# Mamba block and ternary FFN on one core: the row loop gets a hint that names its closing jump

## Chip, cores and metric

The kernel runs on one core of a Trainium2 chip. The metric is the device time of one execution in microseconds (us); lower is better.

## What is computed

Sixteen rows (batch entries) of 512 tokens by 256 features pass one layer: a Mamba block with residual and layer norm, then a gated feed-forward network (FFN) with residual and layer norm. Cut to what matters:

```python
xr = x @ in_w.T; xx, res = split(xr, 2)             # 512 channels each
xx = silu(causal_conv1d(xx, 4 taps) + conv_b)
delta, B, C = split(xx @ xproj_w.T, [16, 32])        # 16 states
delta = softplus(delta @ dt_w.T + dt_b)
state = exp(delta * A) * state + delta * B * xx      # scan over 512 tokens, 512 x 16 states
y = (sum over states of state * C) + xx * D
x = layernorm(x + (y * silu(res)) @ out_w.T)
h = silu(x @ w1 * s1) * (x @ w2 * s2)
h = gelu(h @ h1 * s); h = gelu(h @ h2 * s)
x = layernorm(x + h @ w3 * s)
```

## The kernel before, in words

The rows are pipelined. One iteration `i` of the program handles the state scan of row `i`, the front part (projection, convolution, delta) of row `i+1`, the tail and the first FFN layers of row `i-1`, and the end of the FFN of row `i-2`. An iteration is written out as 64 slots `s`; tables by hand (`T_GATE`, `HALF_AT`, `F_XT` and so on) say in which slot each engine does what. There is no barrier: the engines are tied by semaphores that count up over the whole program, so each engine passes from one iteration to the next by itself.

The scan of a row is 32 pairs of tiles (two tiles of 128 channels by 512 tokens, one state). For a pair, ACT makes `dA` (L630, four tiles ahead) and `dB` (L639), PE transposes `dB` into `scan_ps` (`b_pair`, L387), and DVE runs the recurrence in place (L793) and multiplies by C into one of two buffers `hC` (L803). GpSimd (POOL) then issues a DMA that adds `hC` into `y` (`y_pair`, L972). `hC` has two buffers, so the product of pair p waits (`y_added`, L801) until the addition of pair p-2 has landed; at the start of a row these are the additions of the last two pairs of the row before. In the first slots of a row DVE also waits for ACT's `gate` (L703, used at L884), which needs two products of PE (`in_proj`, L392).

SP loads the FFN weights into `ring` for PE (L322). SP and PE have the loop twice, once in each branch of an `If`; the `Else` branch (`parts` = 1) is the one that runs with these weights.

`main_loop` is called by all five engines. Iterations -1, 0 and 1 are straight code, iterations 2 to 13 are a loop of six passes with two iterations in a pass, and iterations 14 to 17 are straight code. So a jump back to the loop's head stands before rows 4, 6, 8, 10 and 12: five jumps on each engine. Rows 3, 5, 7, 9, 11 and 13 begin in the middle of the loop's body with no jump. Row 2 follows straight code, and row 14 follows the loop's last pass, whose jump is not taken. The steps named in the prediction come in this order in a pass: the pair 31 of the odd row, the jump, then pair 0 of the even row.

Of the kernel before, what the change touches and what calls it, by code (L numbers as in the profile page):

```python
# [36 lines left out]
BATCH, SEQ, DIM = 16, 512, 256  # L37
# [76 lines left out]
def build(nc, x, in_wT, chan, xproj_wT, dt_wT, out_wT, ffn_w, ffn_s, w3_s, ident_in, out):  # L114
# [3 lines left out]
    with ExitStack() as ctx:  # L118
# [135 lines left out]
        def main_loop(eng, iteration, *args):  # L254

            iteration(1, 1, *args)
            with eng.Fori(0, (BATCH - 4) // 2) as j:
                for h in range(2):
                    iteration(2 * j + (2 + h), h, *args)
            for i in range(BATCH - 2, BATCH + 2):  # L260
                iteration(i, i % 2, *args)
# [10 lines left out]
        def _(sp):  # L272
# [98 lines left out]
            with sp.If(general > 0):  # L371
                main_loop(sp, iteration, 2)
            with sp.Else():
                main_loop(sp, iteration, 1)
# [5 lines left out]
        def _(pe):  # L380
# [216 lines left out]
            with pe.If(general > 0):  # L597
                main_loop(pe, iteration, 2)
# [497 lines left out]
```

## Time and profile before

| | us |
|---|---|
| median of 3 runs | 3029.41 |
| lowest and highest run | 3025.27, 3033.98 |
| span of the profiled execution | 3028.2 |
| DVE busy in it | 2531.2 (84%) |
| PE busy | 2526.1 (83%) |
| ACT busy | 2185.9 (72%) |
| POOL busy | 1393.6 (46%) |

The profile gives the profiled execution's time as its span, from the first instruction of the program to the last; the median of the timed runs is 1.2 us above that span. The page's chain of the work that ended last goes back only some 45 us from the end, so for the middle rows one has to read the stretches themselves. In views of a line, a "q" behind an engine's name means its sequencer, the part that waits, branches and issues.

### The profile page before, as it was taken

The page shows a single profiled execution, that of the slowest core. Times are in us where ns is not written, and L with a number is a line of the kernel's source. Part 1 is how long each engine was busy: PE and PEld are TensorE (multiplying, and loading weights), DVE is VectorE, ACT ScalarE, POOL GpSimd, SP SyncE. Part 2 cuts the span into 40 slices and gives each one's busy share as a digit, 9 for nine tenths or more (in the row PEclk, how much of TensorE's full clock was granted, in tenths as well). Part 3 has the DMA queues.
Part 4 walks back from the last instruction along what each step waited for, and adds up shares of the span by engine and source line. Part 5 has one row for each costly group of instructions (what it writes and reads, how often), then busy time and mean ns, then how long its engine had stood idle before and what let it go on. Part 6 is the DMA issues. An engine that isn't in the chain of part 4 may idle for free. (4 is left out here: it accounts for less than half of the span.)

```text
span 3028.2 us, 42165 instructions
## 1 busy us (share of the span) xinstructions
PE 2526.1 (83%) x12290; PEld 1880.9 (62%) x12290; DVE 2531.2 (84%) x2497; ACT 2185.9 (72%) x3335; POOL 1393.6 (46%) x1476
## 2 busy tenths in 40 slices
PE   4245798998989898898989889898988989898888
PEld 1223566675666767576666757666665757667667
DVE  3677988889898888989899888989888898989740
ACT  2777686786868688686868778696877969687721
POOL 0112445554544554454545445354445545445554
PEclk7556899999999999999999999999999999999999
DMA  1897778787888888788888878787787879888943
GB/s 54 266 317 175 170 186 206 185 206 189 199 198 190 202 190 204 187 206 190 200 191 198 204 189 206 192 202 190 187 203 188 208 193 210 201 190 203 226 116 115
DMA packets 230199, 585.55 MB, mean 193 GB/s; under 512 B 26016, under 2 KB 26400, under 8 KB 229808
## 3 DMA queue, kind: packets, MB, share of 16 engines
q0 software_dynamic: 73728, 268.47, 48.4%
q1 hardware_dynamic: 119344, 246.86, 23.3%
q10 hardware_dynamic: 36864, 67.13, 7.8%
q8 instruction: 115, 1.88, 0.3%
q14 instruction: 148, 1.21, 0.1%
HBM read 281.93 MB, written 31.98 MB: 104 GB/s over the span
## 5 line engine op out<-in xcount | busy, mean ns | idle before, releaser
L793 DVE TENSOR_TENSOR_SCAN scan_ps<-dA,scan_ps 128x1024 f32<-128x1024 f32 x512 | 1171.3, 2288 | 150.1 <-PE scan_ps L387 150.0
L972 POOL DMA_DIRECT2D y<-hC x512 | 452.2, 883 | 1225.6 <-DVE hC L803 1166.7
L387 PE MATMUL scan_ps<-ident,dB 128*128 128x128 f32 x4096 | 591.3, 291 | 259.0 <-DVE hC L803 227.1
L639 ACT ACTIVATE dB<-duT,bT 128x512 f32<-128x512 f32 x1024 | 725.0, 712 | 83.2 <-PE scan_ps L387 83.1
L630 ACT ACTIVATE dA<-delta,a_neg 128x512 f32<-128x512 f32 (+1 forms) x1024 | 710.4, 712 | 62.3 <-DVE hC L803 36.8
L387 PEld LDWEIGHTS scan_ps<-ident,dB 128*128 128x128 f32 x4096 | 499.0, 149 | 410.2 <-DVE hC L803 245.8
L803 DVE TENSOR_TENSOR hC<-scan_ps,c_rows_sb 128x1024 f32<-128x1024 f32 x512 | 623.5, 1218 | 96.0 <-DMA y<-hC 89.1
L501 PE MATMUL ffn_ps<-hb_hi,ring 128*128 128x512 f32 x1536 | 655.8, 427 | 43.8 <-POOL hb_lo L1011 25.7
L501 PE MATMUL ffn_ps<-hb_lo,ring 128*128 128x512 f32 x1536 | 612.2, 399 | 0.0
L501 PE MATMUL ffn_ps<-ha_hi,ring 128*128 128x512 f32 x1024 | 436.5, 426 | 4.7 <-POOL ha_lo L1011 4.6
L501 PE MATMUL ffn_ps<-ha_lo,ring 128*128 128x512 f32 x1024 | 402.9, 393 | 0.0
L501 PEld LDWEIGHTS ffn_ps<-hb_hi,ring 128*128 128x128 f32 x1536 | 297.1, 193 | 135.2 <-DVE gate L903 32.2
L1011 POOL TENSOR_TENSOR ha_lo<-x,ha_hi 128x512 fp32r<-128x512 f32 x256 | 328.2, 1282 | 21.2
L501 PEld LDWEIGHTS ffn_ps<-hb_lo,ring 128*128 128x128 f32 x1536 | 296.9, 193 | 60.5 <-issue 7.7
L392 PE MATMUL misc_ps<-out_st,inw 128*128 128x512 f32 x512 | 260.6, 634 | 56.7 <-DVE y L817 42.8
L501 PEld LDWEIGHTS ffn_ps<-ha_hi,ring 128*128 128x128 f32 x1024 | 193.4, 189 | 99.4 <-issue 50.6
L1009 POOL CAST ha_hi<-x 128x512 fp32r<-128x512 f32 x256 | 198.0, 773 | 95.0 <-DVE x L910 66.4
L712 ACT ACTIVATE x<-ffn_ps,fs 128x512 f32<-128x512 f32 x256 | 171.3, 688 | 79.1 <-PE ffn_ps L501 77.7
L501 PEld LDWEIGHTS ffn_ps<-ha_lo,ring 128*128 128x128 f32 x1024 | 193.9, 189 | 46.8 <-issue 11.3
L721 ACT ACTIVATE gate<-ffn_ps,s_half 128x512 f32<-128x512 f32 x128 | 88.2, 689 | 152.4 <-PE ffn_ps L501 152.0
L392 PEld LDWEIGHTS misc_ps<-out_st,inw 128*128 128x128 f32 x512 | 92.6, 198 | 142.4 <-issue 65.7
L1011 POOL TENSOR_TENSOR hb_lo<-x,hb_hi 128x512 fp32r<-128x512 f32 x128 | 172.4, 1347 | 10.7
(89 smaller groups left out, 2975.8 us busy)
## 6 DMA issues: line engine op xcount, KB each, us to landing
y<-hC POOLq DMA_DIRECT2D x512, 512.0 KB, 5.7
ring<-split_weights SPq DMA_DIRECT2D x704, 256.0 KB, 4.3
c_rows_sb<-c_rows ACTq DMA_DIRECT2D x256, 256.0 KB, 3.9
xt<-x_tok SPq DMA_DIRECT2D x32, 512.0 KB, 5.4
x<-ffn_w SPq DMA_DIRECT2D x22, 512.0 KB, 9.9
split_weights<-ha_hi SPq DMA_DIRECT2D x22, 512.0 KB, 5.0
split_weights<-ha_lo SPq DMA_DIRECT2D x22, 512.0 KB, 7.1
out_tok<-out_st SPq DMA_DIRECT2D x16, 512.0 KB, 2.9
```

The source lines that it names most:

```text
L387: mm = nc.tensor.transpose(dst[:, j * P:(j + 1) * P], src(j), ident[:])
L392: mm = nc.tensor.matmul(misc_ps[:], inw[:, k, col * P:(col + 1) * P], xT[:, k, :], start=(k == 0), stop=(k == KD - 1))
L501: mm = nc.tensor.matmul(dst, w, a, start=(first and n == 0), stop=(last and n == len(steps) - 1))
L630: nc.scalar.activation(dA[:, s % DA_RING, s % 2:], delta2[:, par, c, s % 2:], ACT.Exp, scale=a_neg[:, c, n:n + 1]).then_inc(dA_ready, 1)
L639: nc.scalar.activation(dB[:, n % 2, t, :], duT[:, t, :], ACT.Copy, scale=bT2[:, par, t, n:n + 1]).then_inc(dB_ready, 1)
L712: nc.scalar.activation(x32[:, i % X32, :], ffn_ps[(2 * HC + i) % 3][:], ACT.Gelu, scale=fs[:, 2 + i // HC, i % HC:i % HC + 1]).then_inc(ge ...
L721: nc.scalar.activation(gate[:, o % 2, :], ffn_ps[2 * o % 3][:], ACT.Tanh, scale=s1_half[:, o:o + 1]).then_inc(l1_tanh, 1)
L793: nc.vector.tensor_tensor_scan(b, dA[:, a:a + 2, :].rearrange("p a l -> p (a l)"), b, 0.0, ALU.mult, ALU.add).then_inc(scan_done, 1)
L803: nc.vector.tensor_tensor(hC[:, p % 2], scan_ps[:, h:h + 2, :], c_rows[:, n % 2].unsqueeze(1).to_broadcast([P, 2, SEQ]), ALU.mult).then_in ...
L972: pool.dma_start(y2[:, par, c:c + 2, :], hC[:, p % 2], accum_op=ALU.add).then_inc(y_added[p % 2], 16)
L1009: nc.gpsimd.tensor_copy(hi[:, i % HC, :], x32[:, i % X32, :]).then_inc(ffn_hi, 1)
L1011: nc.gpsimd.tensor_tensor(lo[:, i % HC, :], x32[:, i % X32, :], hi[:, i % HC, :].bitcast(F32), ALU.subtract).then_inc(ffn_lo, 1)
```

## The change

```diff
         def main_loop(eng, iteration, *args):
 
             iteration(1, 1, *args)
-            with eng.Fori(0, (BATCH - 4) // 2) as j:
+            with nc.Fori(0, (BATCH - 4) // 2, engines=[eng.engine], hint_back_edge=True) as j:
                 for h in range(2):
                     iteration(2 * j + (2 + h), h, *args)
             for i in range(BATCH - 2, BATCH + 2):
```

The loop, its bounds, its body and its counter stay. With `hint_back_edge=True` one instruction is added as the first of every pass, on each engine: BRANCH_PREFETCH_HINT. [...] It runs six times on each engine. No other instruction is added, removed or moved.

On DVE, at the loop's head, behind the last product of iteration 1 (the branch row ahead of the hint is the step into the loop, the ISA row is the loop counter):

```order
 L803 TENSOR_TENSOR hC<-scan_ps,c_rows_sb 128x1024
 L257 UNCONDITIONAL_BRANCH
+L257 BRANCH_PREFETCH_HINT
 L257 ISA
 L793 SCALAR_TENSOR_TENSOR scan_ps<-dA,scan_ps 128x1024
```

The hint now stands ahead of the counter and of the first scan of each even row. [...]

On PE, at the head of the loop that runs (the second of its two), behind an FFN product of iteration 1:

```order
 L501 MATMUL ffn_ps<-hb_lo,ring 128x512
 L257 UNCONDITIONAL_BRANCH
+L257 BRANCH_PREFETCH_HINT
 L257 ISA
 L387 MATMUL scan_ps<-ident,dB 128x128 x8
```

It stands ahead of the transposes of pair 1. ACT, POOL and SP have the same single row added at the same place.

## Rows read from the trace of the kernel before

**Rows 1.** The page: span, busy time by engine, DMA queues of instruction code.

```profile
span 3028.2 us, 42165 instructions
...
PE 2526.1 (83%) x12290; PEld 1880.9 (62%) x12290; DVE 2531.2 (84%) x2497; ACT 2185.9 (72%) x3335; POOL 1393.6 (46%) x1476
...
q8 instruction: 115, 1.88, 0.3%
q14 instruction: 148, 1.21, 0.1%
```

**Rows 2.** Line 257, whole trace: count, duration ns min/median/max, first and last start.

```profile
L257 PEldq COMPARE_BRANCH  x6: 83/4770/4953, 809.6 to 2555.7; - x6
...
L257 ACTq COMPARE_BRANCH  x6: 44/50/54, 811.1 to 2557.2; - x6
...
L257 DVEq COMPARE_BRANCH  x6: 55/63/63, 812.1 to 2556.4; - x6
```

**Rows 3.** Line 257 around the jump before row 6 (1155 to 1180 us).

```profile
L257 DVEq COMPARE_BRANCH  x1: 63/63/63, 1161.1 to 1161.1; - x1
...
L257 PEldq FUSED_REGOPS  x1: 63/63/63, 1164.7 to 1164.7; - x1
L257 DVEq FUSED_REGOPS  x1: 85/85/85, 1166.3 to 1166.3; - x1
...
L257 ACTq FUSED_REGOPS  x1: 68/68/68, 1166.5 to 1166.5; - x1
...
L257 SPq COMPARE_BRANCH  x1: 45/45/45, 1171.8 to 1171.8; - x1
L257 SPq FUSED_REGOPS  x1: 59/59/59, 1172.1 to 1172.1; - x1
```

**Rows 4.** Timeline at that jump: start, duration, instruction, idle before and its ender.

```profile
1160.98 1.23 DVE L803 TENSOR_TENSOR hC<-scan_ps,c_rows_sb 128x1024 f32<-128x1024 f32 x1 [0.95 <-DMA y<-hC]
...
1164.85 1.09 PE L387 MATMUL scan_ps<-ident,dB 128*128 128x128 f32 x8 [1.75 <-issue]
...
1166.52 2.30 DVE L793 TENSOR_TENSOR_SCAN scan_ps<-dA,scan_ps 128x1024 f32<-128x1024 f32 x1 [4.31 <-PE scan_ps L387]
...
1172.31 1.23 DVE L803 TENSOR_TENSOR hC<-scan_ps,c_rows_sb 128x1024 f32<-128x1024 f32 x1
1174.69 0.69 DVE L884 SCALAR_TENSOR_TENSOR gate<-gate,misc_ps 128x512 f32<-128x512 f32 x1 [1.16 <-ACT gate L703]
```

**Rows 5.** DVE's timeline: product of pair 1 in rows 7 and 14.

```profile
1347.73 1.23 DVE L803 TENSOR_TENSOR hC<-scan_ps,c_rows_sb 128x1024 f32<-128x1024 f32 x1 [3.79 <-DMA y<-hC]
...
2566.01 1.22 DVE L803 TENSOR_TENSOR hC<-scan_ps,c_rows_sb 128x1024 f32<-128x1024 f32 x1 [1.91 <-DMA y<-hC]
```

**Rows 6.** DMA queues of instruction code, in 1163:1166, 1160.3:1161.7 and 1161.7:1163 us.

```profile
q14 instruction: 3, 0.02, 1.9%
...
q8 instruction: 1, 0.02, 4.4%
...
q8 instruction: 1, 0.02, 6.3%
```

**Rows 7.** DVE by stretch, scan 31 to next row's scan 12: length, busy (count), clock, DMA.

```profile
807.07:877.75 70.68, 60.69 (x70) 0.93 0.85 197
...
2206.15:2276.12 69.97, 60.75 (x71) 0.95 0.86 200
631.95:700.35 68.40, 60.47 (x70) 0.93 0.86 203
...
2029.43:2099.82 70.39, 60.98 (x70) 0.90 0.84 196
2380.69:2448.68 67.99, 60.59 (x70) 0.95 0.88 204
459.31:526.43 67.12, 60.50 (x71) 0.97 0.88 204
2553.13:2619.49 66.36, 60.49 (x71) 0.92 0.89 208
```

## Prediction, made before the changed kernel ran

> **What bounds the kernel now.** I read the page first. DVE is busy 84% of a span of 3028.2 us and PE 83% [rows 1]; neither is full, so time can only be won where both stand. The change touches nothing but the loop's head, so I turned next to the view of the loop's own line. PE's closing branch takes 4.77 us at the median of its six executions, and 0.083 us in the one that is not taken [rows 2]. The branches of DVE and ACT look cheap there, 0.06 us and 0.05 us [rows 2]. That is a trap for the reader: their standing does not lie in the branch's record but behind it. At the jump before row 6, DVE's branch begins at 1161.1 and the next instruction of its sequencer, the loop counter, at 1166.3; ACT's counter is at 1166.5 and PE's at 1164.7 [rows 3]. SP is the contrast: from 1171.8 to 1172.1 [rows 3], so a jump costs about 0.3 us where nothing has to be fetched.
>
> What the others wait for is in the DMA view. There are two queues of instruction code: 115 packets with 1.88 MB, that is 16.3 KB each, and 148 packets with 1.21 MB, 8.2 KB each [rows 1]. Three of the small packets run at 1163 to 1166 us, between the branches of three engines and their resumption, and one of the large ones at 1161.7 to 1163, just ahead of PE's resumption [rows 6]. The code at the loop's head is fetched only after the jump asks for it.
>
> The engine timeline tells what that costs. DVE ends the last product of row 5 at 1162.2 (1160.98 + 1.23) and starts the first scan of row 6 at 1166.52, idle for 4.31 us [rows 4]. The view puts this idle time down to PE's transposes; PE's nearest ones begin only at 1164.85 [rows 4] and serve the next pair, so the ender named is not the cause. DVE's sequencer had no code until 1166.3.
>
> **What the change does, step by step.** The hint itself: six more instructions on each engine. The trace has none of them; the nearest rows are register steps at the same place, 59 to 85 ns [rows 3], so six are about 0.5 us on one engine, nothing at the least. I take 0, because the sequencer has them done while its engine finishes the last product: DVE's branch is done at 1161.2, a resumption with the hint would be near 1161.6 (0.3 us for the jump, 0.09 for the hint), and the engine is busy until 1162.2. Without that cover it would be 0.09 us a pass.
>
> If the hint does what it says, DVE's idle time, 4.31 us at this jump, goes, five times. That would be some 21 us, and it is not the gain. What is late next is the addition of `hC` into `y`. In row 7, which begins with no jump, the product of pair 1 waits 3.79 us for the landing of row 6's last addition [rows 5]; after the jump the same product, at 1172.31, waits for nothing [rows 4], since that addition landed during the stop. The other thing hidden by the stop is small and goes the other way: DVE waits 1.16 us for ACT's gate after the jump [rows 4], as ACT stood too.
>
> So the gain is read from whole stretches of DVE that hold all of this, from the start of pair 31's scan to that of the next row's pair 12. The work in them is the same, 60.5 to 61.0 us [rows 7]. With a jump there are five: 70.68 in the first and 69.97 in the last [rows 7], mean 70.20. In mid-loop, with no jump, there are six: 68.40 first, 67.99 last, the longest 70.39 [rows 7], mean 68.88. In or out of straight code there are two: 67.12 and 66.36 [rows 7], mean 66.74. The gain of a jump is thus at least 70.20 - 68.88 = 1.3 us and at most 70.20 - 66.74 = 3.5 us; over five jumps 6.6 or 17.3 us. The upper one has a claim: the last stretch before row 14 is the same place in the order of work as the five, only the jump is missing. But its row 14 is straight code, whose waits are on constants, while after the change both sides of a jump stay loop code, with its register steps ahead of waits and DMA issues. I take 1.6 us, near the mid-loop rows, so 8.0 us in all.
>
> PE gets less than the others. Its stop of 4.77 us holds the fetch of the block at 1161.7, but a first block ran at 1160.3 to 1161.7 [rows 6], after its branch had begun (4.8 us before 1164.7): the block past the jump, asked for when PE came into the block with the branch. A hint can change what that fetch brings, not when it starts, so PE keeps some 3.4 us of its stop. Cost: none, I hold. DVE, no longer stopped, would want pair 1's transposes after one scan and one product, 2.30 + 1.23 us, so not before 1162.2 + 3.5 = 1165.7; PE ends them at 1165.94 with the whole stop [rows 4], and 1.4 us earlier with what is left of it. If PE kept the whole stop, 0.2 us would be lost.
>
> The sum: 3029.4 - 8.0 = 3021.4, in the profile a span of 3020.2 for 3028.2. I say 3021.4 us.
>
> [...]
>
> **Rivals.** (1) *The hint is not acted on.* Stops stay as they are and the time is 3029.4, plus 0.5 at most. For it: the branch lies a whole pass, 350 us ((2206.15 - 807.07) / 4 [rows 7]) and many blocks, behind its hint, and whatever holds the hint must keep it as long. Against it: only that nothing in the trace speaks for such a loss. Chance 0.12. [...]
>
> (2) *It works, and the mid-loop rows are the wrong measure.* If the jump's boundary turns out like that before row 14, the wait for the landing is 1.91 us and not 3.79 [rows 5], the gain is 2 to 3.5 us a jump, 10 to 17.3 in all, and the time 3012 to 3019. Chance 0.30.
>
> (3) *The loop's exit pays.* [...] At the price of a jump that takes back 1.3 to 3.5 us: 3022.7 to 3024.9. Today the exit costs nothing (0.083 us on PE [rows 2]). Chance 0.15.
>
> (4) *Slower.* [...] Chance 0.06.
>
> The rest, 0.37, is my forecast with 6.6 to 9.5 us won, 3020 to 3023.
>
> **How the numbers follow.** The likeliest case gives 3021.4. The range is from 3013, which takes in nearly all of (2), to 3030.0, which takes in (3) and (1) with the hint's own cost; it leaves out (4) and the tail of (2), under 2 in 10. A measurement of this kernel can tell about 0.3% from no change, 9.1 us, so "faster" means below 3020.3: case (2) and a quarter of my forecast, 0.38. "Same" is the rest of the forecast with (1) and (3), 0.55. "Slower" is (4) with a little for what I have not seen, 0.07.
>
> **What would show it.** Right: the loop counter of DVE and ACT begins within 0.5 us of the branch at the five jumps; PE's branch falls to about 3.4 us at four of them; DVE's idle time ahead of the first scan of rows 4 to 12 goes, and a wait of 2 to 4 us for the landing appears at the product of pair 1 in these rows; the stretches with a jump fall from 70.20 to about 68.6. Wrong: stops unchanged (1); stretches under 68 us (2); a stop of an engine in row 14 with a packet of code behind it (3); more packets of code in a pass and stops in rows 4, 6 and so on (4).

## The result, and the profile after

| | before | after |
|---|---|---|
| median of 5 runs each, us | 3025.54 | 3010.68 |
| lowest and highest of after | | 3005.86, 3015.36 |
| span of the profiled execution | 3028.2 | 3008.9 |

The ratio is 0.9947, with an interval of 0.9926 to 0.9967: faster by some 15 us, where 8 were forecast. The 3010.68 us lie 2.3 below the range that was given, 3013 to 3030.

**Line 257.** The first view to read is that of the loop's line, in the whole trace of after (count, duration in ns min/median/max, first and last start); its branch rows answer to [rows 2].

```profile
L257 PEldq BRANCH_PREFETCH_HINT  x6: 36/36/45, 454.9 to 2191.9; - x6
...
L257 DVEq BRANCH_PREFETCH_HINT  x6: 39/39/56, 455.7 to 2192.6; - x6
...
L257 PEldq COMPARE_BRANCH  x6: 88/357/390, 801.9 to 2536.6; - x6
...
L257 DVEq COMPARE_BRANCH  x6: 61/68/90, 802.6 to 2537.0; - x6
```

The hint costs some 0.04 us a pass and is acted on. PE's branch fell from 4.77 to 0.36 us, and not to the 3.4 us that were forecast. The same line at the jump before row 6 answers to [rows 3]:

```profile
L257 PEldq COMPARE_BRANCH  x1: 354/354/354, 1148.6 to 1148.6; - x1
...
L257 DVEq COMPARE_BRANCH  x1: 74/74/74, 1149.1 to 1149.1; - x1
L257 DVEq BRANCH_PREFETCH_HINT  x1: 39/39/39, 1149.7 to 1149.7; - x1
L257 DVEq FUSED_REGOPS  x1: 85/85/85, 1149.8 to 1149.8; - x1
```

From DVE's branch to its counter it is 0.6 us (0.60 to 0.67 at the five jumps) and was 5.2; ACT's counter now begins 0.5 us behind its branch.

**The jump, in DVE's timeline** (start, duration, instruction, idle before and its ender), beside [rows 4]:

```profile
1144.90 1.23 DVE L803 TENSOR_TENSOR hC<-scan_ps,c_rows_sb 128x1024 f32<-128x1024 f32 x1 [1.37 <-DMA y<-hC]
...
1149.04 1.22 DVE L803 TENSOR_TENSOR hC<-scan_ps,c_rows_sb 128x1024 f32<-128x1024 f32 x1 [0.33 <-DMA y<-hC]
1150.18 2.29 DVE L793 TENSOR_TENSOR_SCAN scan_ps<-dA,scan_ps 128x1024 f32<-128x1024 f32 x1
...
1158.05 1.22 DVE L803 TENSOR_TENSOR hC<-scan_ps,c_rows_sb 128x1024 f32<-128x1024 f32 x1 [2.12 <-DMA y<-hC]
```

The stop of 4.31 us is gone and the landing takes its place, as forecast: 2.12 us here and 0.88 to 2.42 at the five jumps, nearer to row 14's 1.91 of [rows 5] than to the 3.79. New is the first row: the product of pair 30, ahead of the jump, waits 1.37 us (before, 0.2).

**DVE by stretch**, pair 31's scan to the next row's pair 12, as in [rows 7] (length, busy and count, granted clock, DMA): four of the five with a jump (the fourth is like the third, 68.00), the first and last of the six in mid-loop, and rows 2 and 14.

```profile
799.37:866.03 66.66, 60.87 (x70) 0.95 0.88 205
1146.05:1212.84 66.79, 60.50 (x70) 0.92 0.88 204
1493.39:1561.39 68.00, 60.59 (x71) 0.90 0.84 200
...
2188.97:2255.36 66.39, 60.48 (x70) 0.95 0.88 207
...
626.32:694.06 67.74, 60.77 (x70) 0.92 0.88 203
...
2360.59:2427.00 66.41, 60.66 (x70) 0.92 0.88 206
...
452.35:519.23 66.88, 60.49 (x71) 0.92 0.89 205
2534.05:2600.20 66.15, 60.45 (x70) 0.95 0.89 210
```

With a jump the mean is 67.17 us (before 70.20), in mid-loop 67.19 (before 68.88). The second was held fixed in the prediction, and moved. A stretch from pair 31 flatters, though, as the wait at pair 30 lies ahead of it. Measured from pair 28's scan, which takes that wait in, the means go from 81.99 to 80.07 us with a jump and from 80.72 to 79.50 in mid-loop.

The whole loop, pair 12 of row 2 to pair 12 of row 14, took 2619.49 - 526.43 = 2093.1 us and takes 2600.20 - 519.23 = 2081.0: 12.1 us less. It is made of 5 x 1.92 = 9.6 us won at the five jumps, 6 x 1.22 = 7.3 won in mid-loop, 4.1 lost between pair 12 and pair 28 of the twelve rows (93.39 to 93.73 us each) and 0.7 lost on the way into row 14. The span lost 19.3 us. Of the rest 4.7 us lie in row 1 (next), and 2.5 ahead of it: row 1's first scan starts anywhere from 282 to 290 us in the traces below, with no relation to the edits that I can see.

**Row 1**, straight code that the change does not touch, lost another part. PE's idle times over 2 us of 284 to 306 us, before:

```profile
294.43 0.90 PE L387 MATMUL scan_ps<-ident,dB 128*128 128x128 f32 x3 [7.31 <-issue]
299.43 1.22 PE L387 MATMUL scan_ps<-ident,dB 128*128 128x128 f32 x5 [4.09 <-issue]
```

and after:

```profile
292.19 1.97 PE L387 MATMUL scan_ps<-ident,dB 128*128 128x128 f32 x8 [7.57 <-issue]
```

Both versions stand for some 7 us behind the jump into the `Else` branch. Before, PE ran three of the pair's eight transposes and stopped a second time, 4.09 us. That stop is gone, and of PE's large code packets two run there (289.8 and 294.4 us) where before there were three (292.0, 297.0 and 300.7). Nothing near it is changed; the never-run loop in the other branch has a hint too, and additions there, which never run, take the second stop away as well (24, 72, 136 and 200 of them, runs 10 and 12 to 15). So I put it down to where PE's code lies. From row 1's first scan to row 2's pair 12 it was 239.2 us and is 234.5.

**Row 14** pays for the exit, as rival 3 had it. DVE's timeline of after:

```profile
2611.91 1.22 DVE L803 TENSOR_TENSOR hC<-scan_ps,c_rows_sb 128x1024 f32<-128x1024 f32 x1 [1.97 <-issue]
```

and in the same stretch PE, POOL and ACT:

```profile
2613.18 1.37 PE L387 MATMUL scan_ps<-ident,dB 128*128 128x128 f32 x8 [2.79 <-DVE hC L803]
2613.73 0.87 POOL L972 DMA_DIRECT2D y<-hC  x1 [5.26 <-DVE hC L803]
2616.30 0.69 ACT L721 ACTIVATE gate<-ffn_ps,s_half 128x512 f32<-128x512 f32 x1 [5.40 <-PE ffn_ps L501]
```

The same three in the kernel before:

```profile
2630.42 1.09 PE L387 MATMUL scan_ps<-ident,dB 128*128 128x128 f32 x8 [0.72 <-DVE hC L803]
2630.97 0.87 POOL L972 DMA_DIRECT2D y<-hC  x1 [3.21 <-DVE hC L803]
2632.47 0.69 ACT L721 ACTIVATE gate<-ffn_ps,s_half 128x512 f32<-128x512 f32 x1 [2.29 <-PE ffn_ps L501]
```

DVE waits for nothing that the profile shows; it stands for 1.97 us, some 75 us behind the exit (its branch not taken is at 2537.0). Two more of the small code packets run near it than before (2610.2 to 2622.1 us). The longer idle times of PE, POOL and ACT need no stop of their own: PE and POOL go on as soon as DVE's product has ended at 2613.13, and ACT waits for PE. Pair 12 to pair 19 of row 14 takes 45.5 us, before 42.4.

**Code packets** of after, from the page, beside [rows 1]: 5 and 12 fewer.

```profile
q8 instruction: 110, 1.80, 0.3%
q14 instruction: 136, 1.11, 0.1%
```

### The profile page after: what moved, and what is told of

It is laid out like the page before. It is cut to its first block and busy times, and to the rows that moved or that the text cites. A ratio compares the mean times of both kernels' runs of the same rounds, so it can differ in the third digit from the quotient of the medians.

```text
span 3008.9 us, 42195 instructions
## 1 busy us (share of the span) xinstructions
PE 2524.2 (84%) x12290; PEld 1882.8 (63%) x12290; DVE 2530.6 (84%) x2497; ACT 2186.8 (73%) x3335; POOL 1392.9 (46%) x1476
```

## The experiments

All ratios are to the kernel before, run on the same chip. For each trace the table has four numbers from the starts of DVE's scans, in us: A, from row 1's first scan to row 2's pair 12; B, the loop, from there to row 14's pair 12; C, from there to the end of the span (so the part ahead of row 1 is in none of the three); D, the mean of the five stretches with a jump (with four rows in a pass two of the five have one, in straight code none). A ratio stands on 5 to 12 executions of the version, A to D on one profiled execution. That of version 5 was the slowest of its eleven, 14.8 us over their median, so its B may be that much too high; the same kernel twice ("after" and "after, again") differs by 3.1 us in B.

| version | ratio | A | B | C | D |
|---|---|---|---|---|---|
| before | 1 | 239.2 | 2093.1 | 408.7 | 70.20 |
| after | 0.9947 | 234.5 | 2081.0 | 408.7 | 67.17 |
| after, again | 0.9955 | 235.3 | 2084.1 | 408.4 | 67.51 |
| hint not on PE | 0.9989 | 239.4 | 2086.1 | 411.0 | 68.29 |
| one addition in the dead branch | 1.0005 | 238.2 | 2094.6 | 405.5 | 69.91 |
| hint everywhere but the dead loop | 0.9969 | 239.4 | 2085.0 | 411.7 | 67.44 |
| hint on PE only, both loops | 1.0025 | 235.3 | 2115.4 | 407.1 | 72.28 |
| hint in the dead loop only | 1.0033 | 234.8 | 2111.5 | 405.1 | 72.47 |
| four rows in a pass | 0.9944 | 234.0 | 2075.5 | 404.1 | 68.21 |
| straight code | 0.986 | 233.6 | 2051.4 | 407.4 | 66.86 |
| four rows, hint | 0.9926 | 233.8 | 2072.3 | 410.9 | 67.84 |
| hint as 0.9969, 72 additions | 0.9942 | 233.7 | 2077.8 | 409.9 | 66.97 |
| hint on PE's live loop only | 1.0031 | 239.6 | 2098.0 | 405.1 | 71.74 |
| no hint, 72 additions | 1.0002 | 235.3 | 2100.7 | 407.4 | 72.09 |
| hint, 24 additions | 0.9955 | 235.1 | 2079.2 | 406.2 | 67.01 |
| hint, 136 additions | 0.9931 | 234.5 | 2072.3 | 414.3 | 67.97 |
| hint, 200 additions | 0.9954 | 234.2 | 2078.5 | 410.7 | 67.87 |

"Dead" is PE's never-run branch (`parts` = 2) with its copy of the loop.

### 1. The kernel after, a second time

> The changed kernel once more, for its size beside the others. Theory A: the gain has two parts, about 12 us from the five jumps in the loop, and about 4 us from PE's code lying one place further on, which takes away a second stop of PE just behind the If's jump (in row 1). Theory B: all of the gain comes from the jumps. Both expect the same here: 14 to 17 us faster than before, ratio 0.994 to 0.996.

Measured: 3014.02 us, ratio 0.9955 (0.9937 to 0.9972). Row 1's second stop is absent again, PE's branch is 0.36 us again. The gain of 13 to 16 us and both oddities are the kernel's, not one execution's.

### 2. The hint on all engines but PE

```diff
-nc.Fori(..., engines=[eng.engine], hint_back_edge=True)
+nc.Fori(..., engines=[eng.engine], hint_back_edge=eng.engine != nc.tensor.engine)
```

> The hint on ACT, DVE, POOL and SP; PE's program is that of before. Theory A: PE's second stop of about 4.3 us behind the If's jump is back, row 1 is about 4 us longer than in the changed kernel, and 8 to 12 us are won (ratio 0.996 to 0.9975). Theory B (the jumps alone, PE's stop not on the path): as the changed kernel, 14 to 17 us. Theory C (PE's stop of 4.8 us at the jumps is what holds the row): under 3 us won.

Measured: 3025.61 us, ratio 0.9989 (0.9975 to 1.0004). PE's branch has its 4.6 us back and row 1 its second stop (4.2 us). Of after's 15 us some 10 to 13 (0.9955 or 0.9947 against 0.9989) hang on PE's two hints, against "cost: none" in the prediction. The next two runs ask which of them.

### 3. One addition to a semaphore at the end of the dead branch

```diff
             with pe.If(general > 0):
-                main_loop(pe, iteration, 2)
+                main_loop(pe, iteration, 2); pe.sem_inc(low_total, 1)
```

> The kernel before, with one more instruction on PE in the If's branch that never runs, so that the Else branch lies one place further on, with no hint anywhere. Theory A: the second stop of PE behind the If's jump is gone (one block of code fewer is fetched at about 290 us), the stops at the five jumps stay, 3 to 5 us faster (ratio 0.9985). Theory B: nothing changes, ratio 1.000.

Measured: 3029.54 us, ratio 1.0005 (0.9991 to 1.0018). The second stop stays (5.4 us), and comes one weight load earlier, behind three of the pair's in place of four. So the stop does follow the place of the code, but one place is not enough to be rid of it: my first theory, that the hint's own single place did it, fell.

### 4. The hint everywhere but in the dead loop

```diff
+nc.Fori(..., hint_back_edge=(eng.engine, args) != (nc.tensor.engine, (2,)))
```

> The changed kernel without the hint in PE's loop that never runs, so that PE's Else branch lies where it lay before; all hints that execute are there. Theory A: PE's second stop behind the If's jump is back and 10 to 13 us are won instead of 16 (ratio 0.9955 to 0.9968). Theory B: as the changed kernel, 14 to 17 us.

Measured: 3019.58 us, ratio 0.9969 (0.9952 to 0.9986). In line 257 of its trace PE keeps most of what the prediction let it keep:

```profile
L257 PEldq COMPARE_BRANCH  x6: 88/2822/3216, 804.3 to 2543.6; - x6
```

and PE's timeline in row 1 has the second stop:

```profile
290.61 0.90 PE L387 MATMUL scan_ps<-ident,dB 128*128 128x128 f32 x3 [7.45 <-issue]
295.32 1.23 PE L387 MATMUL scan_ps<-ident,dB 128*128 128x128 f32 x5 [3.81 <-issue]
```

This is the change as the prediction saw it, hints on code that stays where it was, and it is worth 0.31%, 9.4 us, for 8.0 forecast; the interval is 4 to 15 us. The trace alone shows less: of 8.8 us, 3.9 lie ahead of row 1, and the loop with what follows it (B and C) gives 5.1. The landing wait at the product of pair 1 is 2.0 to 3.1 us behind the five jumps.

### 5 and 6. The hint on PE alone, and in the dead loop alone

```diff
+nc.Fori(..., hint_back_edge=eng.engine == nc.tensor.engine)                    # 5
+nc.Fori(..., hint_back_edge=(eng.engine, args) == (nc.tensor.engine, (2,)))    # 6
```

> The hint on PE alone (both of its loops); ACT, DVE, POOL and SP as before. Theory A2: the place of PE's code gives 4 us in row 1, and PE's stop at the jumps falls from 4.8 to 0.4 us, but DVE and ACT still have no code for 4 to 5 us at each jump, so the loop gains under 2 us: 4 to 6 us faster in all (ratio 0.998 to 0.9987), and no stop at the loop's exit in row 14. Theory C2 (PE's stop is what holds the loop): 10 us or more faster.

> One hint only, in PE's loop that never runs. No hint is executed; only the place of PE's later code can change. Theory A2 (the hinted loop moves the code behind it by more than its own place): row 1 is 4 us shorter, one block of PE's code fewer is fetched near 290 us, the five stops stay: 3 to 5 us faster, ratio 0.9985. Theory D (the second stop went for another reason, as by an executed hint): no change, ratio 1.000, row 1 as before at 176 us.

Measured: 3034.65 us, ratio 1.0025 (1.0011 to 1.0040), and 3037.59 us, ratio 1.0033 (1.0021 to 1.0045). Both are slower, and version 6 never executes the instruction that it adds. Row 1 gains in both (A is 235.3 and 234.8), the loop loses more (B up by 22 and 18; up to 15 of the 22 may belong to the long execution that was profiled). Three of DVE's five stretches with a jump in version 5:

```profile
1158.04:1231.49 73.45, 60.60 (x71) 0.88 0.79 186
1513.54:1586.54 73.00, 60.51 (x70) 0.88 0.79 185
...
2222.14:2293.07 70.93, 60.95 (x71) 0.90 0.83 194
```

The third number goes with the length: the granted clock of TensorE is 0.88 where a stretch takes 73 us, 0.90 where it takes 71, and 0.93 and 0.95 at the two with a jump in [rows 7]. It does not set the length alone, as after's stretch of 68.00 us has 0.90 too. Runs 11 and 12 take this apart.

### 7 and 9. Four rows in a pass, without and with the hint

```diff
-            with eng.Fori(0, (BATCH - 4) // 2) as j:
-                for h in range(2):
-                    iteration(2 * j + (2 + h), h, *args)
+            with eng.Fori(0, (BATCH - 4) // 4) as j:
+                for h in range(4):
+                    iteration(4 * j + (2 + h), h % 2, *args)
```

> The kernel before with four iterations in a pass and three passes, no hint: two jumps in place of five. If a jump costs what the changed kernel gives back, (14 - 4) / 5 = 2 us each, three fewer give 6 us, and PE's code lies elsewhere, so 0 or 4 us more by chance: 5 to 10 us faster. If the loop gain came from something else than the stops, no change.

> Four rows in a pass and so two jumps (as in the version with two jumps, ratio 0.9944), now with the hint on every engine. Theory A, a hint is worth what the stops of DVE, ACT and PE cost, 70.20 - 67.17 = 3.0 us a jump (stretches of DVE from pair 31's scan to pair 12's): the two stretches with a jump fall from 70.3 to about 67, and the time falls by 6 us less some 2 us for the exit in row 14, so ratio 0.993 and 4 us below the version with two jumps. Rival, the hint's gain lies in where PE's code stands and hardly in the jumps: the stretches stay near 70, or fall while others rise, and the time is that of the version with two jumps within 2 us, or above it.

Measured: 3009.41 us, ratio 0.9944 (0.9927 to 0.9961), and with the hint 3003.26 us, ratio 0.9926 (0.9899 to 0.9952). Three of five jumps fewer give the same time as the hint on all five, but not all of it is the jumps': 5.2 us are in A, as row 1 has one long stop here too, of 6.60 us, and of the 17.6 in B (from pair 28's scan, as above) some 11 lie at rows 4, 8 and 12, which lost their jump, and 12 in mid-loop rows that never had one, with 4 lost inside the rows. DVE's two stretches with a jump, without the hint:

```profile
1146.05:1216.39 70.34, 60.86 (x70) 0.95 0.85 198
1836.81:1906.95 70.14, 60.81 (x71) 0.93 0.85 197
```

and with it:

```profile
1140.10:1207.41 67.31, 60.58 (x70) 0.92 0.88 204
1829.75:1896.65 66.90, 60.68 (x71) 0.95 0.90 206
```

So the hint takes 3.1 us out of such a stretch, near the top of the prediction's bounds (1.3 to 3.5), and the odd rows stay at 67.0 and 67.1. The net in the loop is less: rows 4, 8 and 12 rise from 66.9 to 68.3, B falls by 3.2 us for two jumps, and the intervals of the two ratios overlap. SP, whose jump took 0.3 us from branch to counter with two rows in a pass, takes 2.7 and 3.1 us with four and 0.3 again with the hint.

### 8. All rows as straight code

```diff
-            with eng.Fori(0, (BATCH - 4) // 2) as j:
-                for h in range(2):
-                    iteration(2 * j + (2 + h), h, *args)
+            for i in range(2, BATCH - 2):
+                iteration(i, i % 2, *args)
```

> The twelve middle iterations written out, no loop, no jump, no hint, no register steps in them. Theory A2: no stop at a jump and none at the exit, so at least the changed kernel's gain and its exit's 2 to 3 us: 14 to 20 us faster. Rival: mid-loop rows also gain from waits on constants (boundary before row 14 had 2.1 us less than those in mid-loop), 25 us or more. Rival on the other side: far more code to fetch, each engine once per block, and the DMA queues are full: slower than the changed kernel.

Measured: 2982.90 us, ratio 0.9860 (0.9832 to 0.9888), the best version here. Its span is 47.1 us under that of before: 5.6 in A, 41.7 in B, 1.3 in C (row 1 began 1.4 us later). Of B's 41.7, 5 x (81.99 - 78.95) = 15.2 us lie at the five jumps (pair 28's scan to pair 12's) and 6 x (80.72 - 78.88) = 11.0 in mid-loop; 12 x (93.39 - 92.05) = 16.1 lie between pair 12 and pair 28 of the rows, where there is no jump at all. DVE's groups (busy us, mean ns, idle before and its enders), of before:

```profile
L793 DVE TENSOR_TENSOR_SCAN scan_ps<-dA,scan_ps 128x1024 f32<-128x1024 f32 x512 | 1171.3, 2288 | 150.1 <-PE scan_ps L387 150.0
...
L910 DVE SCALAR_TENSOR_TENSOR x<-gate,s_half,ffn_ps 128x512 f32<-128x512 f32 x128 | 95.7, 748 | 18.5 <-DVE gate L903 8.0 <-PE ffn_ps L501 3.0
```

and of straight code (its lines are one lower):

```profile
L792 DVE TENSOR_TENSOR_SCAN scan_ps<-dA,scan_ps 128x1024 f32<-128x1024 f32 x512 | 1170.5, 2286 | 117.1 <-PE scan_ps L386 115.1
...
L909 DVE SCALAR_TENSOR_TENSOR x<-gate,s_half,ffn_ps 128x512 f32<-128x512 f32 x128 | 95.7, 747 | 4.9 <-PE ffn_ps L500 0.4
```

The scans' idle time falls by 33.0 us, that of the FFN's last step by 13.6. The work is the same to 1 us. What the loop costs besides its jumps is argued here, not isolated: in straight code the waits are on constants, without the loop's register steps ahead of them. At the line of the product's wait for its scan (`scan_done`), DVE's sequencer has 372 such steps of 40 ns in before:

```profile
L802 DVEq ALU_OP  x372: 40/40/47, 472.2 to 2556.2; - x186
```

and none at that line (L801) of straight code. Straight code was not far more to fetch either: 100 and 91 code packets, for 115 and 148.

### 10, 13, 14 and 15. The hint as in 4, with 72, 24, 136 and 200 additions in the dead branch

```diff
-                main_loop(pe, iteration, 2)
+                main_loop(pe, iteration, 2); [pe.sem_inc(low_total, 1) for _ in range(72)]
```

> The hint on every loop but PE's never-run one (the version with ratio 0.9969), with 72 additions to a semaphore at the end of PE's never-run branch, so that PE's code behind it stands 72 instructions later. Theory A, it was the place of PE's code that made the kernel after better than that version: PE's blocks are fetched some 8 us ahead of its branch again, its branch falls from 3 us to about 0.4, the second stop of row 1 (4 us) goes, and the ratio is near that of the kernel after, 0.995. Rival B, the hint in the never-run loop acts by itself: all stays as in the version without pads, branch 1.8 to 3.2 us, second stop there, ratio 0.997.

> Hints as in the version with 72 additions in PE's never-run branch (ratio 0.9942), with 24 of them. Theory A, two places decide: the border of a block just behind the If's jump (second stop of row 1, 4 us) and the one just ahead of the loop's jump (PE's branch, 3 us). 24 instructions move PE's fetch some 3 us ahead of where it was (9 us for 72): the second stop goes, the branch of PE falls to about 0.4 us, ratio 0.993 to 0.996. Rival C, every place has a price of its own, by where its fetch falls among the additions into y: ratio 0.997 or above although both stops are gone, with longer waits at a product or a lower granted clock in the stretches.

> The same with 136 additions: the fetch falls some 17 us ahead of the jump. Theory A: both stops gone, ratio 0.993 to 0.996, like the version with 72. Rival C: other waits by the place of the fetch, ratio 0.997 or above, or below 0.992.

> The same with 200 additions: the fetch of the head falls some 25 us ahead of the jump, and the next one may come just behind it. Theory A: both stops gone, ratio 0.993 to 0.996. Rival C: a stop of PE just behind the jump, as the second block is asked for too late, or other waits by the place of the fetch: ratio 0.997 or above.

Measured: 3007.84 us, ratio 0.9942 (0.9922 to 0.9962) with 72; 3011.61, 0.9955 (0.9939 to 0.9971) with 24; 3007.00, 0.9931 (0.9912 to 0.9950) with 136; 3013.44, 0.9954 (0.9937 to 0.9972) with 200. None of the additions ever runs. With 72 of them PE's branch is that of after:

```profile
L257 PEldq COMPARE_BRANCH  x6: 87/357/386, 796.9 to 2530.7; - x6
```

and row 1 has one stop, of 5.96 us, up to 288.68.

So another place of PE's code gives all that after had over version 4, without the hint in the dead loop. In version 4 PE's fetch begins between 0.6 us ahead of the start of its branch and 0.8 behind it, with 72 additions 8.7 to 12.1 ahead. With 24 additions it begins 7.6 to 10.2 us ahead of the branch, as in after (7.7 to 9.0), and not 3 as expected; with 136 it is some 14. All four are without the second stop (A is 233.6 to 235.3 in the twelve traces without it and 238.2 to 239.6 in the five that have it). Three have a branch of 0.36 us; with 200, PE's fetch falls at the jump again (0.2 to 1.1 us behind its start, branch 2.87 us at the median) and the ratio is 0.9954 all the same, so the branch's remainder costs little. The theory of two decisive borders stands roughly; a spread of 0.0024 among the four is left, within their intervals. Three of these overlap that of version 4 (0.9952 to 0.9986), that of 136 additions does not; that the stops go is shown by the traces.

### 11. The hint on PE's live loop only

```diff
+nc.Fori(..., hint_back_edge=eng.engine == nc.tensor.engine and args != (2,))
```

> The hint on PE's live loop alone, none in its never-run loop and none on the other engines. Theory A, the loss of the version with both of PE's hints (ratio 1.0025) comes from the place of PE's code, which moves a wait of PE ahead of the jump and lets its clock fall: here the code stays where it was, PE's branch is 2 to 3 us and not 4.8, the product of pair 30 waits 0.2 us, no jump shows a granted clock under 0.95 more often than before, and the time is that of before within 0.15%, since DVE and ACT stop as before. Rival B, an unstopped PE in front of stopped DVE and ACT is itself what costs: stretches of 72 us and more, ratio 1.002 or above.

Measured: 3035.70 us, ratio 1.0031 (1.0013 to 1.0049). The rival had it: PE's code lies where it was and the version still loses. PE's timeline past the jump before row 6:

```profile
1167.60 0.39 PE L501 MATMUL ffn_ps<-hb_lo,ring 128*128 128x512 f32 x1
1168.81 1.09 PE L387 MATMUL scan_ps<-ident,dB 128*128 128x128 f32 x8 [0.82 <-DVE hC L803]
1171.72 0.79 PE L501 MATMUL ffn_ps<-hb_hi,ring 128*128 128x512 f32 x1 [1.82 <-ACT x L712]
1172.31 0.63 PE L501 MATMUL ffn_ps<-hb_lo,ring 128*128 128x512 f32 x1
```

PE no longer stops at this jump, but DVE and ACT do (5.2 and 5.1 us from branch to counter). So PE gets through its store of work, waits 0.82 us for DVE's product and then 1.82 us for ACT's `x`, and its clock is lower behind that: a product of 128x512 takes 0.63 us where it took 0.39. PE by stretch in the same trace (length, busy and count, granted clock, DMA):

```profile
1165.00:1170.00 5.00, 4.08 (x22) 1.00 0.82 214
1170.00:1175.00 5.00, 3.28 (x8) 0.67 0.77 174
```

0.67 is a mixture of 1.0 and 0.5: the same view shows 1.00 for 1164 to 1168 us and 0.50 for 1172 to 1174. In the kernel before, whose PE stands with the others, the same stretch shows:

```profile
1170.00:1175.00 5.00, 4.08 (x22) 1.00 0.82 192
```

In this trace the granted clock falls to the lower level some 13 us behind each of PE's five branches; in the kernel before it does so behind one of them, after 6 us. DVE then waits 1.58 us for ACT's next gate, at 1177.77, a wait that is under 0.9 us before. That a slow PE holds this gate back, and that a stop kept PE's work together in the kernel before, is my reading; no run isolates it. Against a simple form of it stand the jumps before rows 8 and 12: PE's branch still takes 3.3 and 3.5 us there, its code comes later than at the other three, and these stretches are the dearest (71.85 and 73.69 us for 70.96 to 71.12). The clock over DVE's stretches with a jump is 0.90 or 0.91 in all five.

### 12. 72 additions, no hint

> The kernel before, without any hint, with 72 additions to a semaphore in PE's never-run branch. Theory A (place of PE's code): the trace looks like that of the version with a hint in the never-run loop alone (ratio 1.0033): row 1's second stop gone (4 us won), the product of pair 30 waits 1 to 2 us ahead of each jump, PE's clock falls at some jumps, the stretches with a jump are 71 to 75 us; ratio 1.002 to 1.004. Rival B (the hint itself): as before, stretches 70.2, second stop of 4.1 us there, ratio 1.000.

Measured: 3026.17 us, ratio 1.0002 (0.9982 to 1.0022). The trace is what theory A said; its ratio is not quite. The second stop of row 1 is gone (A 235.3). At a jump, DVE's product of pair 30 and PE behind it wait:

```profile
1147.95 1.23 DVE L803 TENSOR_TENSOR hC<-scan_ps,c_rows_sb 128x1024 f32<-128x1024 f32 x1 [1.57 <-DMA y<-hC]
...
1149.23 1.02 PE L387 MATMUL scan_ps<-ident,dB 128*128 128x128 f32 x5 [2.06 <-DVE hC L803]
```

and PE's clock falls there and again behind its stop:

```profile
1148.00:1153.00 5.00, 3.77 (x16) 0.66 1.02 233
...
1168.00:1176.00 8.00, 8.00 (x26) 0.66 0.54 131
```

The stretches with a jump are up, DVE's dearest this one:

```profile
1149.09:1223.98 74.89, 60.61 (x71) 0.86 0.77 182
```

while those in mid-loop are down, 66.42 to 67.49 us for 67.99 to 70.39 in [rows 7], and the two sums nearly cancel (B is 7.6 us up, A 3.9 down). So mid-loop rows, which have no jump, are worth 68.9 or 67.0 us by where PE's code lies: the prediction's yardstick was itself a matter of place.

## Why the prediction was wrong, point by point

- **The hint costs nothing**: right. 31 to 59 ns, and it lies behind DVE's running product (before row 6 the hint is at 1149.7, the product runs from 1149.04 to 1150.26).
- **DVE's stop goes, the landing's wait comes**: right. 4.31 us became 2.12 at that jump.
- **The size of a jump's gain, 1.6 us**: too small, and made good by luck. With PE's code in its old place (version 4) the gain is 9.4 us for 8.0, with an interval of 4 to 15. The stretches fall by 70.20 - 67.44 = 2.8 us and not 1.6, and the loop's exit, rival 3 with a chance of 0.15, takes some back, as do the rows between pair 12 and pair 28. The exit's price is a stop of DVE of 2.0 to 2.6 us in each of the nine traces with a hint on DVE and in none of the other eight; pair 12 to pair 19 of row 14 takes 45.4 to 47.1 us in the nine and 42.4 to 43.3 in the eight. The mean of C differs by 3.9 us (410.2 and 406.3), but single traces overlap. So the price lies near the 3.5 us that bounded it.
- **PE keeps 3.4 us of its stop**: near in version 4 (1.8 to 3.2 us), wrong in after (0.36). The argument, that the fetch starts only when PE comes into the block with the branch, fits both: in version 4 the fetch begins within 0.8 us of the branch's start at all five jumps, as in before (but for the first, 2.9 us ahead). What it assumed without saying is that the block's border, which no trace shows, stays where it was. In after PE fetched a block 7.7 us ahead of the branch before row 6, and none between that and its resumption.
- **The sum, five jumps of 1.6 us and nothing else**: the step that failed. It put at nothing, without a reason, what the edit does where there is no jump, and "Cost: none" looked only at PE's transposes of pair 1. The change puts a hint into the dead branch as well, and what PE fetches behind it comes at other times: 7.7 to 9.0 us ahead of the branch, for 0.6 ahead to 0.8 behind in version 4. With the executed hints and PE's code at its old place the ratio is 0.9969; at five other places (after and the four padded versions) it is 0.9931 to 0.9955. The place gives 4.7 us in row 1 (A) and, over version 4's single trace, 1 to 13 us of the loop's B (2072.3 to 2084.1 in six traces, for 2085.0), in part by shorter rows in mid-loop. The mid-loop mean of 68.88 us, held fixed as the yardstick, fell to 67.19 in after and was 67.02 with padding alone (version 12).
- **"Cost: none" for what PE keeps of its stop** holds where it was tested: a branch of 0.36 us with 24 additions and of 2.87 with 200 give 0.9955 and 0.9954. PE's whole stop (version 2) gives 0.9989 for version 4's 0.9969, intervals overlapping; if real, that is some 1.2 us a jump and not the 0.2 of the prediction.
- **Rival 2** named the right size of the gain, 10 to 17.3 us. Its reason, a landing wait like that of row 14, is seen too: 0.9 to 2.4 us in after and 2.0 to 3.1 in version 4, for 1.91 there. What it did not have is the exit's price, nor that the measure itself moves with the place of PE's code.
- **Rivals 1 and 4** did not come. The hint runs some 347 us ahead of its jump (DVE, 1149.7 and 1496.4), and the jump takes 0.62 us for 5.26. As for the 0.06 of rival 4, slower: no run shows what it was to come from, and the ratio is 0.9947.

**Left open.** Why one hint in the dead loop moves PE's fetch by far more than one addition does: one addition there (version 3) moves the second stop by one weight load, the hint moves the fetch at the jumps by some 8 us, as much as 24 additions do. The lists of instructions do not show where code lies. Nor is it shown why the hint in the dead loop alone is slower (1.0033, version 6) where 72 additions without a hint are not (1.0002, version 12), though their traces look alike, or why a fetch of PE 5 to 6 us ahead of pair 31 goes with a longer landing wait at pair 30, or how much of the straight version's 16 us inside rows is register steps.

## What to carry to other kernels

The hint on a jump back should be tried on all engines together: here that was faster (0.9947), on all but PE it was hardly to be told from no change (0.9989), and on PE alone it was slower (1.0025 and 1.0031), with PE idle behind engines that still stopped and its granted clock lower. The loop with fewer jumps was as fast as the one with hinted jumps (0.9944), and straight code much faster (0.986). And an edit that adds instructions, even in code that never runs, can move the fetches of what does run: 72 additions moved PE's from about the start of its branch (version 4) to 8.7 to 12.1 us ahead of it (10). A difference of 0.2 to 0.5% is told from that only by padding the same program to another place, and reading which stops moved.

## What the runs showed of the hardware

- BRANCH_PREFETCH_HINT takes 31 to 59 ns in after. From branch to counter a taken jump goes from 4.1 to 5.7 us (DVE, ACT), 4.7 to 5.0 (PE) and 3.3 to 4.2 (POOL) to 0.5 to 0.7 us.
- SP's jump takes 0.3 us with two rows in a pass, hinted or not (before row 6 no code packet runs from 1169.3 to 1180 us in before, and the jump is at 1171.8); with four rows it takes 2.7 and 3.1 us, and 0.3 with the hint.
- The exit of the hinted loop was paid late: DVE stands for 1.97 to 2.63 us in row 14, some 75 us behind the exit in after, in nine of nine traces with the hint on DVE and in none of the eight without.
- PE's second stop behind the `If`'s jump, of 3.8 to 5.4 us, is in the five traces with no hint in the dead loop and at most one addition (two rows in a pass); none is there with 24 to 200 additions.
- Behind idle times of PE of 0.8 and 1.8 us its granted clock was at the lower level for part of the next 5 us: 0.67 in the mean, a product of 128x512 in 0.63 us for 0.39 (version 11).
